# A decoder layer on one core: out-projection tiles moved and paired behind the first hidden units, the softmax tail reordered, and the stretch between the two phases rearranged

### Which function is being tuned?

```
def layer(x, ctx, mask, ...):          # x: 2 x 2048 x 512, ctx: 2 x 77 x 512
    # 1. selective scan (inner 1024, state 16)
    x_proj, z = split(x @ W_in + b_in)
    u = silu(x_proj)
    B, C = split(u @ W_xproj + b_xproj)
    dt = softplus(u @ W_dt + b_dt)
    for t: h = h * exp(dt[t] * A) + dt[t] * u[t] * B[t];  y[t] = h . C[t] + D * u[t]
    x = layernorm(x + (y * silu(z)) @ W_out + b_out)
    # 2. cross attention, 16 heads of 32, 77 context tokens
    q, k, v = x @ wq.T + wq_b, ctx @ wk.T + wk_b, ctx @ wv.T + wv_b
    x = layernorm(x + softmax(where(mask == 0, -1e9, q k / sqrt(32))) v @ wo.T + wo_b)
    # 3. feed-forward (2048)
    hidden = x @ W1 + b1
    q = hidden + 0.1 * (cos(theta) * w_re + sin(theta) * w_im) * w_im * sin(theta + 0.1 * hidden)
    return layernorm(x + relu(q) @ W2 + b2)
```

### What does the change do?

In the first phase the last multiplication by C is done by VectorE in place of GpSimd, and the two additions on the first rows of x (`x0`) move from steps 60 and 61 of the last chunk to steps 38 and 42. In `first()` four tiles of out-projection are done in place of six, the keys of both batches go as one product of 154 columns, and the tiles, the copies of weights and the softmax stand in another order on every engine; that part of the diff is shown for TensorE only. Bodies 1 to 6, not 1 to 5, have an out-projection. In them the two tiles stand behind `hidden(b, 1)` and ahead of all scores, are evacuated into two halves of `p_t` and not into one buffer, and the load of a y tile is issued at the head of the body. In every body ScalarE and VectorE take `probs_out`, `values_high`, `values_low` and `probabilities` at other places among the units; TensorE's order there stays as it was.

```diff
@@ -53,6 +53,7 @@
 PIECES = NJ * 3 + 3
 OUT_TILES = 16
 W_OUT_AT, OUT_AT = 18, 28
+X0_AT = 38
...
@@ -352,7 +354,11 @@
 
             def sums(g):
                 c, j, q = g // 32, g % 32 // 4, g % 4
-                pe.wait_ge(s_hc, 2 * g + 2)
+                if g < TOTAL // 2 - 1:
+                    pe.wait_ge(s_hc, 2 * g + 2)
+                else:
+                    pe.wait_ge(s_hc, 2 * g + 1)
+                    pe.wait_ge(s_hl, 1)
...
@@ -739,6 +745,10 @@
                 scans(pair)
                 if pair % 8 == 2 and pair >= 10:
                     gate(pair // 8 - 1)
+            dve.wait_ge(s_carry, TOTAL)
+            rows = h[:, (TOTAL - 1) // 2 % H_GROUPS, 2:4, :]
+            nc.vector.tensor_tensor(rows, rows, c_rep[:, (NC - 1) % 2:(NC - 1) % 2 + 1, :].broadcast_to([P, 2, TS]), ALU.mult)\
+                .then_inc(s_hl, 1)
             gate(NC * NJ - 1)
 
...
@@ -838,7 +848,8 @@
             nc.gpsimd.affine_select(out=a["ident"][:, :], in_=a["ident"][:, :], compare_op=ALU.not_equal, fill=1.0,
                                     base=0, pattern=[[-1, P]], channel_multiplier=1).then_inc(a["s_ident"], 1)
             for pair in range(TOTAL):
-                weigh(pair)
+                if pair < TOTAL - 1:
+                    weigh(pair)
                 for plan, s in producing(pair):
                     produce(plan, s)
                 s = pair - (NC - 1) * PAIRS
...
                     nc.gpsimd.memset(a["kv_inputs"][-1], 1.0).then_inc(a["s_ones"], 1)
-                if s == 60:
+                if s == X0_AT:
                     pool.wait_ge(s_first, 32)
                     pool.wait_ge(s_oe, 2)
                     nc.gpsimd.tensor_tensor(a["x0"], a["x0"], a["o0"], ALU.add).then_inc(s_fb, 1)
-                if s == 61:
+                if s == X0_AT + 4:
                     pool.wait_ge(s_fb, 1)
...
@@ -864,7 +875,8 @@
 NT = TC // P
 NU = NF // 2
 EARLY_OUT = OUT_TILES // NT
-OPS_FIRST, OPS_UNTIL = 3, 6
+OPS_FIRST, OPS_UNTIL = 2, 7
+Y_PAIRED = 6
 TWO_PI = 2.0 * math.pi
 ROUND = 1.5 * 2.0 ** 23
...
@@ -990,12 +1006,12 @@
                 body(c + 1, 1, batch, True, True, ops(c + 1), True)
 
             def one(c):
-                return (c + OPS_FIRST - 1,)
+                return (c + OPS_FIRST - 1,) if c < OPS_UNTIL else ()
 
             first()
             body(1, 1, 0, True, False, one(1), True)
             for c in range(2, PER_BATCH, 2):
-                two(c, 0, one if c < OPS_UNTIL else lambda c: ())
+                two(c, 0, one)
             with e.Fori(PER_BATCH // 2, CHUNKS // 2 - 1) as h:
...
 
-            def store_projection(i):
+            def store_projection(i, src):
                 sp.wait_ge(s_oe, i + 1)
                 load(a["o"].rearrange("(t p) d -> p t d", p=P)[:, EARLY_OUT * NT + i:EARLY_OUT * NT + i + 1, :],
-                     o_out[:, :].unsqueeze(1), s_ost)
+                     src.unsqueeze(1), s_ost)
+
+            def next_y(i):
+                sp.wait_ge(s_yl, i)
+                load_y(i + (1 if i >= Y_PAIRED else 2) - 1)
 
...
                 for s in range(2):
                     load(w_out[:, s, :, :], a["w_in_rows"][:, :, 2 * D + s * D:2 * D + s * D + D], s_wout)
-                load_next(0, 0)
-                for n in range(2, 6):
+                load_y(1)
+                for n in range(3, 6):
                     load_piece(n)
-                for i in range(OPS_FIRST * NT):
-                    sp.wait_ge(s_yl, i + 1)
-                    if i + 2 <= OPS_FIRST * NT:
-                        load_y(i + 2)
-                    if i + 6 < len(pieces):
-                        load_piece(i + 6)
-                    store_projection(i)
+                next_y(1)
+                next_y(2)
+                load_piece(6)
+                store_projection(0, o_out[:, :])
+                next_y(3)
+                load_piece(7)
+                store_projection(1, o_out[:, :])
+                next_y(4)
+                load_piece(8)
+                store_projection(2, o_out[:, :])
+                load_piece(9)
 
             def body(c, par, batch, front, late, ops, more):
+                if not late:
+                    next_y(Y_PAIRED - 1)
+                    store_projection(OPS_FIRST * NT - 1, o_out[:, :])
+                elif ops:
+                    next_y(ops[0] * NT + 1)
                 if more:
                     sp.wait_ge(s_rwo, c * NT)
                     load(x1[:, 1 - par, :, :], chunk_rows("x", c + 1), s_xin)
...
+                    if late and m < CHUNKS - EARLY_OUT - 1:
+                        next_y(m * NT + 2)
                     for t in range(NT):
-                        i = m * NT + t
-                        if i < (CHUNKS - EARLY_OUT) * NT - 1:
-                            sp.wait_ge(s_yl, i + 1)
-                            load_y(i + 1)
-                        store_projection(i)
+                        store_projection(m * NT + t, out_ring[t])
                 if not front:
                     sp.wait_ge(s_x["w2"], c * NT)
                     load(chunk_rows("out", c - 1), x2[:, 1 - par, :, :], s_out)
...
-            def out_projection(c, i, into):
+            def out_projection(c, i, into, k0=0, k1=NJ):
                 t = i % NT
-                pe.wait_ge(s_yl, i + 1)
-                if i == 0:
-                    pe.wait_ge(s_wout, 32)
-                if into is sps:
-                    pe.wait_ge(s_q, (c + 1) * KD)
-                elif i >= 2:
-                    pe.wait_ge(s_oe, i - 1)
-                else:
-                    pe.wait_ge(s_kv, 4)
-                natural(into[:, t, :], y16, w_out, NJ, t, 0, NJ).then_inc(s_op, 1)
-
-            def keys(batch):
-                if batch == 0:
-                    pe.wait_ge(a["s_kv_loaded"], 16 * (len(a["kv_small_loads"]) + 2))
-                    pe.wait_ge(a["s_ones"], 1)
+                if k0 == 0:
+                    pe.wait_ge(s_yl, i + 1)
+                    if i == 0:
...
@@ -1215,28 +1247,32 @@
                     natural(sps[:, t, :], xa16, w_o, KD, t, 0, KD).then_inc(s_wo, 1)
 
             def first():
-                keys(0)
...
                 scores(0, 0, 0, (0, 1), ())
                 scores(0, 0, 0, (2, 3), ())
                 scores(0, 1, 0, (0, 1), ())
-                keys(1)
                 scores(0, 1, 0, (2, 3), ())
-                values(1)
+                values(1, range(KD), True)
                 out_projection(0, 0, nat)
-                out_projection(0, 1, nat)
-                probs_t(0, 0, (0, 1, 2, 3))
+                probs_t(0, 0, (0, 1))
+                out_projection(0, 1, nat, 0, 3)
+                probs_t(0, 0, (2, 3))
+                out_projection(0, 1, nat, 3, 6)
+                pe.wait_ge(s_kv, 2)
                 attend(0, 0, 0)
-                out_projection(0, 2, nat)
-                probs_t(0, 1, (0, 1, 2, 3))
+                probs_t(0, 1, (0, 1))
+                out_projection(0, 1, nat, 6, NJ)
+                probs_t(0, 1, (2, 3))
+                out_projection(0, 2, nat, 0, 4)
                 attend(0, 1, 0)
+                out_projection(0, 2, nat, 4, NJ)
+                attention_out(0)
                 out_projection(0, 3, nat)
-                attention_out(0)
-                out_projection(0, 4, nat)
-                out_projection(0, 5, nat)
 
             def body(c, par, batch, front, late, ops, more):
                 b, d = c - 1, c - 2
...
@@ -1250,12 +1286,16 @@
                 if front:
                     queries(c)
                 hidden(b, 0)
-                for m in ops:
-                    out_projection(c, m * NT, sps)
-                    out_projection(c, m * NT + 1, sps)
-                if front:
+                if ops:
+                    hidden(b, 1)
+                    for m in ops:
+                        out_projection(c, m * NT, sps)
+                        out_projection(c, m * NT + 1, sps)
                     scores(c, 0, batch, (0, 1), ops)
-                hidden(b, 1)
+                else:
+                    if front:
+                        scores(c, 0, batch, (0, 1), ())
+                    hidden(b, 1)
                 if front:
                     scores(c, 0, batch, (2, 3), ops)
                 hidden(b, 2)
...
+
+            def ring_stored(m):
+                act.wait_ge(s_ost, (m + 1) * NT * 16)
+
...
                 if front:
                     x1_high(c)
                 x2_high(c)
                 if not late:
                     out_evacuated(2 * OPS_FIRST - 1, nat)
-                    weights_high(8)
+                    weights_high(7)
                 if front:
                     queries_out(c, (0, 1, 2, 3))
                 if late:
                     deviation("w2", 2, c - 1)
                 if not late:
+                    y_high(Y_PAIRED - 1)
+                    weights_high(8)
                     weights_high(9)
                 if more:
```

(198 more changed lines are left out.)

67 lines of the change are left out of this document (18 added, 49 removed).

### Where does the old version spend its time?

One profiled execution on the slowest core, in us unless ns is written; L12 is line 12 of the kernel. 1 busy time (PEld: TensorE's weight loads), 2 busy tenths in 40 slices (PEclk: granted clock), 3 DMA queues, 4 the chain that ended last, 5 costly groups with the idle time before them and its releaser, 6 DMA issues. The chain is left out here.

```text
span 3331.4 us, 48893 instructions
## 1 busy us (share of the span) xinstructions
PE 2877.4 (86%) x18996; PEld 1288.0 (39%) x18996; DVE 2689.6 (81%) x3063; ACT 2013.8 (60%) x3622; POOL 1833.0 (55%) x950
## 2 busy tenths in 40 slices
PE   5888878889889889889788887888889998999998
PEld 2222222222222222222222225555556666666665
DVE  3899999999999999999999885555556776667765
ACT  4676776776677677767667543444445555555554
POOL 3697988988978979878879982211111111111100
PEclk8999999999899899999999897999999999999999
DMA  4111112111111111111121435111100000010000
GB/s 148 51 45 49 56 39 66 48 51 42 48 61 48 36 58 48 54 42 54 48 83 42 149 100 195 50 40 40 40 30 24 21 21 21 21 35 27 22 7 14
DMA packets 120118, 172.77 MB, mean 52 GB/s; under 512 B 13265, under 2 KB 48721, under 8 KB 119378
## 3 DMA queue, kind: packets, MB, share of 16 engines
q1 hardware_dynamic: 119890, 169.63, 15.8%
HBM read 100.92 MB, written 66.58 MB: 50 GB/s over the span
## 5 line engine op out<-in xcount | busy, mean ns | idle before, releaser
L780 POOL TENSOR_TENSOR h<-h,c_rep 128x1024 f32<-128x1024 f32 x512 | 1198.8, 2355 | 271.3 <-ACT carry L566 270.6
L713 DVE TENSOR_TENSOR_SCAN h<-r_ps,carry,h 128x512 f32<-128x512 f32 x768 | 942.5, 1272 | 8.3 <-ACT r_ps L560 8.0
L560 ACT ACTIVATE r_ps<-r_ps,decay 128x512 f32<-128x512 f32 x1024 | 631.2, 656 | 353.9 <-PE r_ps L338 353.5
L700 DVE TENSOR_TENSOR h<-u_ps,b_rep 128x1024 f32<-128x1024 f32 x512 | 618.8, 1209 | 59.8 <-PE u_ps L349 58.2
L349 PE MATMUL u_ps<-dtu,spread 32*128 32x512 f16 x2048 | 319.6, 391 | 104.7 <-DVE h L700 104.1
L1769 POOL TENSOR_TENSOR o_in<-o_in,rows 128x1024 f32<-128x1024 f32 x15 | 36.4, 2426 | 620.0 <-DMA o_in<-o_dram 620.0
L338 PE MATMUL r_ps<-dt,spread 32*128 32x512 f16 x2048 | 313.9, 386 | 57.6 <-DVE h L713 44.8
L361 PE MATMUL y_ps<-h,gather 128*32 128x512 f32 x2048 | 288.2, 631 | 61.2 <-POOL h L780 61.2
L713 DVE TENSOR_TENSOR_SCAN h<-r_ps,zero,h 128x512 f32<-128x512 f32 x256 | 314.1, 1271 | 7.8 <-ACT r_ps L560 7.7
L40 PE MATMUL fps<-x,region 128*128 128x256 f16 x1024 | 279.9, 273 | 3.5 <-issue 2.4
L42 PE MATMUL fps<-x,region 128*128 128x256 f16 x1024 | 279.3, 273 | 0.0
(11 more groups left out here) (246 smaller groups left out, 5772.7 us busy)
## 6 DMA issues: line engine op xcount, KB each, us to landing
u_t_dram<-u SPq DMA_DIRECT2D x16, 1024.0 KB, 4.9
z_t_dram<-zs SPq DMA_DIRECT2D x32, 512.0 KB, 3.0
uz<-u_t_dram SPq DMA_DIRECT2D x64, 256.0 KB, 3.8
uz<-z_t_dram SPq DMA_DIRECT2D x64, 256.0 KB, 4.2
y_t_dram<-y SPq DMA_DIRECT2D x64, 256.0 KB, 2.4
region<-y_t_dram SPq DMA_DIRECT2D x32, 256.0 KB, 3.5
result<-x SPq DMA_DIRECT2D x16, 512.0 KB, 2.8
x_t<-dram_x_t SPq DMA_DIRECT2D x15, 512.0 KB, 3.9
```

What stands on the lines that cost most here:

```text
L560: nc.scalar.activation(bank, bank, ACT.Exp, scale=decay[:, col:col + 1]).then_inc(s_da, 1)
L700: nc.vector.tensor_tensor(h[:, g % H_GROUPS, o:o + 2, :], u_ps[:, :, :], b_rep[:, c % 2:c % 2 + 1, :].broadcast_to([P, 2, TS]), ALU.mult). ...
L713: nc.vector.tensor_tensor_scan(row, r_ps[:, 2 * (pair % 2) + o, :], row, start, ALU.mult, ALU.add)\
L780: nc.gpsimd.tensor_tensor(rows, rows, c_rep[:, c % 2:c % 2 + 1, :].broadcast_to([P, 2, TS]), ALU.mult)\
```

### How fast was the old version?

| | |
|---|---|
| time, median of 3 runs | 3333.94 us (3333.69 to 3336.71) |
| the profiled execution | 3333.15 us, span 3331.4 us |
| TensorE busy | 2877.4 us (86%) |
| VectorE busy | 2689.6 us (81%) |
| ScalarE busy | 2013.8 us (60%) |
| GpSimd busy | 1833.0 us (55%) |
| mean granted TensorE clock | 0.945 |
| 1930 to 1987 us, the end of the first phase | TensorE busy 50.68 us, GpSimd 50.75, granted clock 0.96 |
| 1987 to 2100 us, up to the first body | TensorE busy 87.12 us, granted clock 0.76 |
| 2100 to 2520 us, the bodies with out-projection | TensorE busy 361.65 us |
| 2760 to 3240 us, bodies without it | TensorE busy 450.06 us, VectorE 329.30, ScalarE 253.72, granted clock 0.97 |

### What was expected?

The prediction took TensorE as the second phase's bound, with its idle time and slow clock left to win. Terms 70 + 28 + 4 + 8 = 110 us gave 3224 us, range 3190 to 3285.

### What happened to the run time?

The edit saved 4.3% of the run time.

The kernel with the change takes 3191.26 us (3188.49 to 3192.79, 4 runs), against 3335.24 us before; the ratio is 0.9567 (95% interval 0.9551 to 0.9584), some 144 us less. The forecast was 3224 us, with a range of 3190 to 3285: the right side and just inside the range, but 33 us too little gain.

The account below looks back on a forecast made before the run.

Parts of the forecast that it names:

- 4.3 us of wait and 2 us of slow clock behind it, 15 bodies, 95 us: Second phase, first tile's probability transposes: an earlier evacuation and later units 6 and 7 save 95 us, counted as 70.
- The discount: Softmax tail of the 15 bodies: 95 us counted as 70, for unnamed new waits from VectorE's and ScalarE's moved work.
- The 2 us of slow clock: Behind the 4.3 us wait in each body: transposes and matmuls at the lower clock cost about 2 us more.
- unit 7's hid_out: Second half of a body: ScalarE was said to evacuate the first half of the transposes only behind this step.
- The waits for y go, 28 us net in five bodies: Out-projection bodies: early load and hidden unit ahead remove nearly all 33.6 us; later scores cost 1 to 2 per body.
- The first phase's end gives 4 us: End of first phase: 9.5 us of waits for GpSimd's last products shrink by about 4; x0 additions leave there.
- The stretch before the first body gives 18.5 us, 10.5 go back in body 6: Before body 1: two tiles, some 15 us, and part of the waits go; body 6 takes 10.5 back; net about 8.
- The strongest way to the other side: Late units 6 and 7 delay each next body over 6 us, or VectorE binds: some 3350 us; slower given 0.05.

### Why the prediction had the direction right and the gain too small

**The main cause.** Of the 144 us, 97 to 98 are the order in which ScalarE and VectorE take the softmax steps among the feed-forward units: that order alone, put into the kernel before, gave 3237.6 us against 3335.8, and taken out of the changed kernel it gave 3288.3 us against 3191.3. In 15 bodies that is 6.5 us each, 71.7 to 65.2 us for a steady one. ScalarE, which walks a fixed program, stood idle for 4.15 us ahead of sine 5 (the sine step of hidden unit 5), until VectorE had done fraction 5. VectorE took that only behind the normalization of both tiles of probabilities, and ScalarE's evacuation of the probability transposes (the copy to `p_t`) stood behind sine 5 and the next `hid_out`, although its own input was ready at 2817.5 us, 6.2 us before. TensorE's next transposes waited for the evacuation. In the kernel before, TensorE, VectorE, ScalarE, TensorE (start us, us, instruction, idle before it):

```profile
2816.49 1.04 PE L1197 MATMUL sps<-ident,pr 128*77 128x128 f32 x8
2818.57 1.44 DVE L1623 TENSOR_TENSOR pr<-pr,sinv 128x1232 f32<-128x1232 f32 x1
2820.99 0.69 DVE L1576 TENSOR_TENSOR units<-units 128x512 f32<-128x512 f32 x1
2821.72 0.63 ACT L1378 ACTIVATE units<-units 128x512 f32<-128x512 f32 x1 [4.15 <-DVE units L1576]
2823.68 1.08 ACT L1395 ACTIVATE p_t<-sps 77x512 f32<-77x512 f32 x2
2824.41 1.96 PE L1197 MATMUL sps<-ident,pr 128*77 128x128 f32 x8 [4.27 <-ACT p_t L1395]
```

After the change the same stretch of ScalarE's program has the evacuation of both halves around sine 5, and TensorE goes on:

```profile
2851.10 1.06 ACT L1439 ACTIVATE p_t<-sps 77x512 f32<-77x512 f32 x2
2853.57 0.63 ACT L1422 ACTIVATE units<-units 128x512 f32<-128x512 f32 x1 [1.41 <-DVE units L1625]
2854.24 1.08 ACT L1439 ACTIVATE p_t<-sps 77x512 f32<-77x512 f32 x2
```

**Forecast: 4.3 us of wait and 2 us of slow clock behind it, 15 bodies, 95 us.** The size was right: a body gave 6.5 us, 4.3 of wait and 2.2 of TensorE's busy time, 97 us in all. What was made of it was wrong in three ways.

- The discount was the most mis-sized term. From 95 us the prediction took 25 for new waits in the programs of VectorE and ScalarE, without naming one, and counted 70. No such waits came: the steady body afterwards has TensorE busy for 64.6 of 65.1 us and less than 1 us of waits. That is 27 us too little. The stretch before the first body was some 16 us too little as well, the first phase some 6 and the waits for y some 4 too much, which leaves the 33 us by which the forecast missed.
- The 2 us of slow clock were right in size, but they were taken for a cost of their own behind the wait, and the clock alone gives none of them. With 32 matmuls whose result nobody reads put where TensorE waited, the granted clock of a body rose from 0.95 or 0.98 to 1.00, and the time stayed (3336.3 us, ratio 1.0004): 2.3 us of waits for ScalarE's later evacuations stood in their place. That stretch was bound by ScalarE's program, so it took the reordering of the programs to win wait and clock together.
- The evacuation was said to stand behind unit 7's hid_out. It stood behind unit 6's, and behind the 4.15 us that ScalarE waited for fraction 5. VectorE's order was thus a part of the cause, which the prediction had not told: ScalarE's new order alone gives 59 us, VectorE's new order of the normalization alone 20 us, both with `values_low` (VectorE's low part of the attention values) moved 98 us.

The Trainium skill, "TensorE: Matmul & The Clock Gate", section "What's actually happening", says that the slow clock is the default and that activity lifts it; the run with those added matmuls agrees, with 1.00 where 0.95 to 0.98 had been granted. The same page, section "Terms", puts the penalty of a slow stretch at its length times one less the clock ratio. Where TensorE itself was bound, in the changed kernel with the load of the second y tile put back late, the run agrees, 5.5 us at half clock costing 2.7 us. In the steady body with ScalarE's old order it disagrees, since removing the slow stretch gave nothing.

**Forecast: The waits for y go, 28 us net in five bodies.** Right in mechanism for four of the five bodies, and somewhat too large. In bodies 2 to 6 the early load does it: with only the load of the second y tile put back to its old place, the changed kernel took 3221.8 us, 30.6 us more, about 6.1 us in each (3.7 us of wait and some 2.5 us of slow matmuls). With the old softmax order the changed kernel's bodies 2 to 5 take 341.5 us in place of 365.4, 23.9 us less. In body 1 the forecast failed: 7.1 of the 8.6 us of wait stayed. GpSimd's low part of y stands there behind four additions to x, which wait for a load until 2075.4 us and run until 2088.8. That body fell from 99.7 to 92.5 us with the old softmax order, but 6.7 of the 7.2 us are the out-projection matmuls that moved out of it. So the waits for y gave about 24 us and not 28. The scores behind the tiles wait 1.8 us a body, 1.0 more than before; 1 to 2 were foreseen.

**Forecast: The first phase's end gives 4 us.** Locally right, in total next to nothing. VectorE closes every eight pairs with a gating product. From the last but one of these to the last it is 21.0 us in place of 25.9. But the two x0 additions, taken away from there, cost GpSimd 2.35 us each in the middle of the chunk (after):

```profile
1900.70 2.35 POOL L866 TENSOR_TENSOR region<-region 128x1024 f32<-128x1024 f32 x1
1917.52 2.36 POOL L869 TENSOR_TENSOR region<-region,x_t 128x1024 f32<-128x1024 f32 x1
```

The two stretches between gates that hold them are 32.8 and 32.9 us long and not 31.0, in all three profiled executions with the new first phase against all five with the old. That takes back 3.7 of the 4.9 us. The 1.2 us that are left can't be told from the scatter: the second phase starts at 1996.3 to 2002.3 us with the old first phase and at 1994.0 to 1998.8 with the new, in the two compared here at 1996.6 and 1998.8. The prediction had put the additions at nothing in their new place.

**Forecast: The stretch before the first body gives 18.5 us, 10.5 go back in body 6.** Under-sized: 28.9 us came off up to chunk 0's residual (91.3 to 62.4), and another 6.7 us behind it, where most of the moved matmuls had stood, so about 35.6 us. Up to the residual TensorE's idle time fell from 18.2 to 4.1 us. The waits for the evacuation of the probabilities, 13.0 us with 11.8 in one piece, are gone from it, where the forecast had taken only 3 to 4 us of all waits. TensorE's busy time fell by 14.7 us (73.1 to 58.3), while the granted clock rose from 0.76 to 0.88. Half of that was not in the forecast, the merged product of the keys: twice 32 matmuls of 77 columns were 14.2 us, and one set of 32 with 154 columns is 6.6. No part of this stretch was run alone. Body 6 is 11.8 us longer than its neighbours, near the 10.5 foreseen.

**The strongest way to the other side**, that units 6 and 7, now late, hold up the next body by over 6 us, or that VectorE becomes the bound, did not come: in the steady bodies of the changed kernel TensorE's wait for the late units' `act_low` is 0.3 us at most, and VectorE is busy for 49.5 of 65.1 us.

### What carries over to other kernels?

When an engine waits for a short instruction of another engine, look at what that other engine waited for ahead of it in its own program: here the 4.3 us wait of TensorE for an evacuation was ScalarE's 4.15 us wait for a step of another chain that happened to stand first. Test whether the idle time or the clock behind it is worth anything by filling it with work; if the time stays, the bound is in the other engine's order, and the order is what to change. And where a reorder's gain is counted from a wait and the neighbouring engines have slack (VectorE was busy 50 of 72 us, ScalarE 38), do not discount it without a named wait that would take its place. Last, when a kernel is split by marks, count the work on both sides of each mark: here most of the matmuls that a change in `first()` moved away had been in the row of body 1.

### What did the runs show of the hardware that was not expected?

- The same kind of wait costs differently by what binds behind it. A 3.8 us wait ahead of the out-projection was followed by thirteen matmuls at 0.43 us and cost 6.5 us in all; behind the 4.3 us wait in the softmax tail the matmuls were as slow, and with work in place of the wait they were fast and the time stayed (ratio 1.0004, 0.9994 to 1.0014).
- Doubling the columns of the fp32 product of the keys cost less than double. At a granted clock of 0.50, matmuls of 77 columns start 0.21 us apart (7.1 us for 32) and those of 154 columns 0.26 us. The second half of the 154-column set ran at 1.00, 0.13 us apart, so that all 32 took 6.6 us. The merge was not run alone.
